# First experts' tiles inside the attention's block, the middle by groups of four tiles, another order in the second half

## The edit

The block `experts0` is gone. Its tiles, now 23, follow the attention inside `first_half`, with 3 buffers for weights, inputs and results instead of 6; inputs and results lie in the two `fill` buffers. A token's row in the slots now carries its number, and a tile's results are scattered by these numbers straight to the tokens' places in `tok0`, instead of being stored by slots and gathered later.

```diff
+        e_w = [sb(f"e_w{r}", [P, D["W"][0].shape[2]]) for r in range(e_ahead)]
+        e_x_in = [fill[0][:, 2 * r:2 * r + 2, :] for r in range(e_ahead)]
+        e_y_out = [fill[1][:, 2 * r:2 * r + 2, 0:P] for r in range(e_ahead)]
...
+        def e_load_w(sp, i):
+            r = i % e_ahead
+            e = sp.value_load(R.tile_expert[0:1, i:i + 1], min_val=0, max_val=E - 1)
+            wait_if(sp, s["e_down_ok"], i - e_ahead + 1)
+            wait_if(sp, s["e_y_ok"], i - e_ahead + 1)
+            sp.dma_start(e_w[r][:], D["W"][0][e, :, :]).then_inc(e_w_in[r], 16)
+            sp.dma_start(e_b_down[r][:], D["b2"][bass.ds(e, 1), :].to_broadcast([P, P])).then_inc(e_w_in[r], 16)
+
+        def e_load_x(sp, i):
+            r = i % e_ahead
+            wait_if(sp, R.arrived[r], 32 * (i // e_ahead))
...
+            sp.dma_start(e_x_in[r][:], D["slots0"][SLOTS * i:SLOTS * (i + 1), :].rearrange("(t p) d -> p t d", p=P)
+                         ).then_inc(e_x_ready[r], 16)
...
+            for i in range(e_ahead, e_tiles):
+                e_load_w(sp, i)
+                e_load_x(sp, i)
...
+        def e_turn(pe, i):
+            r = i % e_ahead
+            pe.wait_ge(e_x_ready[r], 16 * (i // e_ahead + 1))
+            wait_if(pe, s["e_x_ok"], i)
...
+        def e_tile(pe, i):
+            if i + 2 < e_tiles:
+                e_turn(pe, i + 2)
+            if i + 1 < e_tiles:
+                e_up(pe, i + 1)
+            e_down(pe, i)
...
+        def e_send(pool, i):
+            r = i % e_ahead
+            pool.wait_ge(s["e_y_ok"], i + 1)
+            for k in range(2):
+                pool.indirect_dma_start(D["tok0"], bass.IndirectOffsetOnAxis(
+                    ap=e_x_in[r][:, k, P:P + 1].bitcast(I32), axis=0), e_y_out[r][:, k, :], None
+                    ).then_inc(R.arrived[r], 16)
```

```diff
+                sp.dma_start(y[r][:], D["tok0"][GT * P * g:GT * P * (g + 1), :].rearrange("(t p) d -> p t d", p=P)
+                             ).then_inc(y_in[r], 16)
...
+            act.activation(y[r][:], y[r][:], ACT.Silu).then_inc(s["gate_ok"], 1)
...
+            pool.tensor_tensor(y[r][:], y[r][:], R.s[:, group(g), :], ALU.mult).then_inc(s["prod_ok"], 1)
...
+                dve.tensor_tensor(R.x[:, group(g), :], R.x[:, group(g), :], y[g % loaded][:], ALU.add
+                                  ).then_inc(s["x_ok"], 1)
```

```diff
-OF_DVE1 = tuple(range(6, B))
+OF_DVE1 = tuple(range(10, B))
...
-            attend(pe, first)
+            attend(pe, range(B))
...
-            attend(pe, rest)
+            sh_up(pe, late[0])
+            for i in late:
+                if i + 1 in late:
+                    sh_up(pe, i + 1)
+                sh_down(pe, i)
```

More of the change, by code:

```diff
@@ L82, in wait_if, with middle @@
         eng.wait_ge(sem, value)
-def route1(nc, R, f):
-    tag, tops, routed = "r1_", 2, ROUTED1
+def middle(nc, R, D, f):
+    tag, loaded = "m_", 4
     with ExitStack() as ctx:
@@ L93, in sb, with ps @@
             return ctx.enter_context(nc.sbuf_tensor(tag + name, shape, dt))
[L95 to L99, removed]
+        def ps(name):
+            return ctx.enter_context(nc.psum_tensor(tag + name, [P, 512], F32))
+        y = [sb(f"y{r}", [P, GT, P]) for r in range(loaded)]
+        stats, shift = sb("stats", [P, NT, 6]), sb("shift", [P, NT])
@@ L100, in route1 @@
+        best, first, pos_f = sb("best", [P, NT]), sb("first", [P, NT]), sb("pos_f", [P, NT])
+        hit, chosen, sel = (sb(name, [P, NT, E]) for name in ("hit", "chosen", "sel"))
         mask_bf = sb("mask_bf", [P, E, NT], BF16)
-        count, upto, slot = sb("count", [P, E, NT]), sb("upto", [P, E, NT]), sb("slot", [P, E, NT])
+        count, upto, slot = (sb(name, [P, E, NT]) for name in ("count", "upto", "slot"))
         over = sb("over", [P, E, B * S // SLOTS])
-        tiles, last, start = sb("tiles", [P, E]), sb("last", [P, E]), sb("start", [P, E])
@@ L111, in route1 @@
[L111 to L115, removed]
+        total, tiles, ends, start = (sb(name, [P, E]) for name in ("total", "tiles", "ends", "start"))
+        before, owner = sb("before", [P, ROUTED1, E]), sb("owner", [P, ROUTED1])
@@ new lines, in middle @@
+        lin, pre, hid = ([sb(f"{name}{u}", [P, 2 * SLOTS]) for u in range(2)] for name in ("lin", "pre", "hid"))
+        p_x = [ps(f"x{u}") for u in range(2)]
+        p_g = ps("g")
+        ph = [[ps(f"h{u}{n}") for n in range(2)] for u in range(2)]
+        s = {n: sem(tag + n) for n in (
+            "tables_in", "gate_ok", "prod_ok", "x_ok", "stats_ok", "mv_ok", "eps_ok", "rstd_ok", "shift_ok", "xn_ok",
+            "xn_dve", "turned", "xt_ok", "gated", "steps", "mask_ok", "ranked",
+            "up_ok", "read_ok", "hid_ok", "down_ok", "y_ok")}
@@ L116, in route1, with group, _ @@
+        y_in = [sem(f"{tag}y_in{r}") for r in range(loaded)]
         block = ctx.enter_context(nc.Block())
         per_tile = [P, NT, E]
+        own = range(SHARED0)
+        p_y = p_x
+        def group(g):
+            return slice(GT * g, GT * (g + 1))
+        @block.sync
+        def _(sp):
+            sem.clear_old(sp)
+            for g in range(NG):
+                r = g % loaded
+                wait_if(sp, s["x_ok"], g - loaded + 1)
+                sp.dma_start(y[r][:], D["tok0"][GT * P * g:GT * P * (g + 1), :].rearrange("(t p) d -> p t d", p=P)
+                             ).then_inc(y_in[r], 16)
+                if g == loaded - 1:
+                    sp.dma_start(f.w_sh[:], D["W"][1][E, :, :]).then_inc(s["tables_in"], 16)
+            sp.dma_start(f.cos_sin[:], D["cos_sin"]).then_inc(s["tables_in"], 16)
+            sp.dma_start(f.decay[:], D["decay"].rearrange("(t p) k -> p t k", p=P)).then_inc(s["tables_in"], 16)
+            sp.wait_ge(s["tables_in"], 48)
@@ new lines, in turn, with router @@
+        def turn(pe, g):
+            wait_if(pe, s["xt_ok"], g - 1)
+            pe.wait_ge(s["xn_ok"], GT * (g + 1))
+            for k in range(GT):
+                mm = pe.transpose(p_x[g % 2][:, k * P:(k + 1) * P], R.xn[:, GT * g + k, 0:P], R.ident[:])
+            mm.then_inc(s["turned"], 1)
+        def router(pe, g):
+            pe.wait_ge(s["xt_ok"], g + 1)
+            for t in range(GT * g, GT * (g + 1)):
+                mm = pe.matmul(p_g[:, E * t:E * (t + 1)], R.xt[:, P * t:P * (t + 1)], R.gate_w[1][:],
+                               start=True, stop=True)
+            mm.then_inc(s["gated"], 1)
@@ new lines, in rank, with up @@
+        def rank(pe):
+            pe.wait_ge(s["mask_ok"], 1)
+            flat = mask_bf[:].rearrange("p e t -> p (e t)")
+            pe.matmul(p_g[:, 0:E * NT], R.upper_bf[:], flat, start=True, stop=True)
+            pe.matmul(p_g[:, E * NT:2 * E * NT], R.ones_bf[:], flat, start=True, stop=True).then_inc(s["ranked"], 1)
+        def up(pe, i):
+            u = i % 2
+            if i == 0:
+                pe.wait_ge(s["tables_in"], 48)
+            wait_if(pe, s["read_ok"], 2 * (i - 1))
+            for c in range(4):
+                mm = pe.matmul(ph[u][c // 2][:, c % 2 * SLOTS:(c % 2 + 1) * SLOTS], f.w_sh[:, c * P:(c + 1) * P],
+                               R.xt[:, SLOTS * i:SLOTS * (i + 1)], start=True, stop=True)
+            mm.then_inc(s["up_ok"], 1)
@@ new lines, in down @@
+        def down(pe, i):
+            u = i % 2
+            wait_if(pe, s["y_ok"], i - 1)
+            pe.wait_ge(s["hid_ok"], i + 1)
+            for k in range(2):
+                for c in range(2):
+                    at = c * SLOTS + k * P
+                    mm = pe.matmul(p_y[u][:, k * P:(k + 1) * P], hid[u][:, at:at + P],
+                                   f.w_sh[:, (4 + c) * P:(5 + c) * P], start=(c == 0), stop=(c == 1))
+            mm.then_inc(s["down_ok"], 1)
+        @block.tensor
@@ new lines, in _, with gate @@
+        def _(pe):
+            for g in range(NG):
+                turn(pe, g)
+                if g:
+                    router(pe, g - 1)
+            router(pe, NG - 1)
+            up(pe, 0)
+            for i in own:
+                if i + 1 in own:
+                    up(pe, i + 1)
+                if i == 3:
+                    rank(pe)
+                down(pe, i)
+        def gate(act, g):
+            r = g % loaded
+            act.wait_ge(y_in[r], 16 * (g // loaded + 1))
+            act.activation(y[r][:], y[r][:], ACT.Silu).then_inc(s["gate_ok"], 1)
@@ new lines, in normalise, with copy_xt @@
+        def normalise(act, g):
+            act.wait_ge(s["shift_ok"], g + 1)
+            for t in range(GT * g, GT * (g + 1)):
+                act.activation(R.xn[:, t, 0:P], R.x[:, t, :], ACT.Identity, bias=shift[:, t:t + 1],
+                               scale=R.rstd[:, t:t + 1]).then_inc(s["xn_ok"], 1)
+        def copy_xt(act, g):
+            act.wait_ge(s["turned"], g + 1)
+            act.activation(R.xt[:, GT * P * g:GT * P * (g + 1)], p_x[g % 2][:], ACT.Copy).then_inc(s["xt_ok"], 1)
@@ new lines, in read_up, with read_y @@
+        def read_up(act, i):
+            u = i % 2
```

(305 more changed lines are left out.)

458 lines of the change are left out of this document (90 added, 368 removed).

## The program it belongs to

```python
x = L0_attn_x                                    # 16 x 256 x 128
xn = _layernorm(x)
s = _L0_attn_ref(xn, ...)                        # 16 heads, causal, relative bias, then layernorm
g = _silu(_L0_ffn_ref(xn, gate_W, gate_b, W1, b1, W2, b2))    # top 1 of 8 experts, 128-512-128, gelu
x = x + s * g
xn = _layernorm(x)
s = _L1_attn_ref(xn, W_Q, W_K, W_V)              # one head, rotary, decay
g = _silu(_L1_ffn_ref(xn, Wr, rb, W1, W2, W3, Ws1, Ws2, Ws3))  # top 2 of 8 experts and a shared one, 128-256-128
x = x + s * g
```

## Where the time went without the edit

| what | value |
|---|---|
| median of 3 runs | 796.54 us |
| profiled execution, its time / its span | 797.68 / 795.8 us |
| mean granted TensorE clock | 0.878 |
| busy: PE, DVE, ACT, POOL | 80%, 59%, 46%, 55% |
| first block's last work / first matmuls of `experts0` | about 333 / 349 us |
| end of `experts0`'s matmuls | 442.3 us |
| first gather of `combine0` | 445.8 us |
| first matmul of the second half | 530.05 us |
| first routed tile of the second half | 629.4 us |
| last routed matmul | 744.6 us |

### Profiler output for the unedited kernel

How to read it: one execution, slowest core, us unless ns; L and a number is a source line. 1 busy time by engine, 2 the same in 40 slices (tenths; PEclk the granted TensorE clock), 3 DMA queues, 4 the chain that set the end, 5 groups by cost and what they waited for, 6 DMA issues and landing times. The chain is left out here.

```text
span 795.8 us, 15774 instructions
## 1 busy us (share of the span) xinstructions
PE 639.0 (80%) x4820; PEld 528.0 (66%) x4820; DVE 469.6 (59%) x1927; ACT 365.6 (46%) x895; POOL 434.0 (55%) x529
## 2 busy tenths in 40 slices
PE   6888998999999988349999215959899799999830
PEld 4766666666666665239999204849799699999730
DVE  6497787777778776214444357554576233333596
ACT  6365776667677665224444222212255433333231
POOL 8355878777787777100000486127577356666534
PEclk9579999899999999759999655689999799999965
DMA  8584344344544330076774311024111268775353
GB/s 258 145 252 123 116 121 146 116 135 122 171 128 120 117 119 8 5 219 201 224 230 142 105 44 36 1 74 149 41 53 53 75 205 238 239 237 169 100 146 105
DMA packets 93391, 105.23 MB, mean 132 GB/s; under 512 B 9632, under 2 KB 74784, under 8 KB 93312
## 3 DMA queue, kind: packets, MB, share of 16 engines
q1 hardware_dynamic: 84272, 82.39, 35.1%
q0 software_dynamic: 7168, 16.14, 6.2%
q10 hardware_dynamic: 1872, 5.75, 1.9%
HBM read 69.78 MB, written 34.46 MB: 131 GB/s over the span
## 5 line engine op out<-in xcount | busy, mean ns | idle before, releaser
L1015 DVE CUSTOM_DVE_ANT_0 a_high<-a_p_s,a_bias_q 128x256 f32<-128x256 f32 x256 | 106.7, 417 | 54.6 <-PE a_p_s L774 52.8
L1224 POOL TENSOR_TENSOR a_high<-a_high,a_top 128x768 f32<-128x768 f32 x64 | 94.1, 1470 | 78.0 <-DVE a_top L1015 69.9
L935 ACT ACTIVATE a_prob<-a_p_t 128x384 f32<-128x384 f32 x192 | 93.3, 497 | 93.2 <-PE a_p_t L788 92.5
L1442 POOL DMA_INDIRECT tok<-h_y_out,h_x_in x78 | 74.9, 960 | 48.0 <-DVE h_y_out L1748 35.8
L484 POOL DMA_INDIRECT m_f<-slots_out,k_pos x32 | 30.9, 967 | 122.9 <-POOLq L262 113.8
L1435 POOL DMA_INDIRECT slots<-k_xn,k_pos x64 | 64.1, 1002 | 39.8 <-issue 13.4
L773 PE MATMUL a_p_s<-a_kst,a_qst 72*128 72x256 bf16 x256 | 74.0, 291 | 8.9 <-DVE a_top L1015 8.9
L786 PE MATMUL a_p_t<-k_ident,a_low 128*128 128x128 f32 x256 | 76.2, 298 | 2.9 <-ACT a_prob L935 0.8
L1525 PE MATMUL h_k<-h_x_t,h_w 128*128 128x256 f32 x312 | 75.8, 387 | 0.0
L1741 DVE TENSOR_TENSOR h_hid<-h_k,h_pre 128x512 f32<-128x512 f32 x39 | 27.0, 692 | 78.9 <-ACT h_pre L1653 78.9
L1015 DVE CUSTOM_DVE_ANT_0 a_low<-a_p_s,a_bias_q 128x128 f32<-128x128 f32 x256 | 73.2, 286 | 0.0
(11 more groups left out here) (231 smaller groups left out, 1610.4 us busy)
## 6 DMA issues: line engine op xcount, KB each, us to landing
h_w<-in_W SPq DMA_DIRECT2D x39, 384.0 KB, 3.3
e_w<-in_W SPq DMA_DIRECT2D x24, 514.0 KB, 3.5
a_kst<-parts SPq DMA_DIRECT2D x32, 288.0 KB
a_qst<-parts SPq DMA_DIRECT2D x32, 288.0 KB
parts<-a_part SPq DMA_DIRECT2D x32, 192.0 KB, 2.4
slots<-a_fill ACTq DMA_DIRECT2D x13, 432.0 KB, 5.7
h_x_in<-slots SPq DMA_DIRECT2D x39, 144.0 KB, 3.2
h_top<-tok SPq DMA_DIRECT2D x16, 256.0 KB, 3.4
```

What stands on the lines that cost most here:

```text
L935: act.activation(prob[m % 2][x][:], p_t[n % 2][:, 0:S + P], ACT.Exp).then_inc(s["prob_ok"], 1)
L1015: dve.tensor_tensor_reduce(out=out[:, x, :], in0=p_s[n % banks][:, cols], in1=bias_q[:, h, at], scale=1.0, scalar=-3.0e38, op0=ALU.add, op ...
L1224: pool.tensor_tensor(arg[:, 0:subtracted, :], arg[:, 0:subtracted, :], top[r][:, t, 0:subtracted].unsqueeze(2).to_broadcast([P, subtracted ...
L1442: pool.indirect_dma_start(D["tok1"], bass.IndirectOffsetOnAxis(ap=x_in[r][:, k, P:P + 1].bitcast(I32), axis=0), y_out[r][:, k, :], None).t ...
```

## On the chip

The edit cost 22.0% of the run time.

The changed kernel takes 972.2 us (median of 10 runs, 968.21 to 978.41) against 797.55 us for the kernel before in the same session: ratio 1.2198, 95% interval 1.2166 to 1.223. The profiled execution spans 968.3 us, 172.5 us more than before.

A forecast was written before the change was run, and what follows sets the result against it. The prediction took the exposed round trip in the first experts, with the lowered clock, to bound the kernel: 797 + 210 - 55 = 952 us. It forecast 950 us, range 885 to 1000.

The forecast's parts named there:

- The round trip on PE's path: First experts: result, two scatters, landing and input reload exposed on PE at twenty tiles, 7.4 us each, 148 us.
- The clock in the pauses: First experts: idle PE lowers the granted clock; PE work for 23 tiles takes about 160 us instead of 96.
- The idle turn between attention and experts, 16 us: Between attention and first experts: the idle turn falls away, a gain of about 16 us.
- The middle by groups of four, 25 us: Middle: tile-by-tile gathers become loads and operations of four tiles, gaining about 20 us, with shorter routing 5 more.
- The second half, 15 us: Second half: two shared tiles less and 6 DVE batches at the end instead of 10, gaining about 15 us, an estimate.
- that case: First experts: no round trip on PE's path, 4.0 us a tile kept, only gains left; kernel about 740 us.

## Looking back

### Why the prediction was right, and where its terms were off

The prediction said 950 us, in a range of 885 to 1000, and slower; 972.2 was measured. The cause that it named is the cause found: TensorE (PE) waits at nearly every tile of the first experts until the result before has been scattered and its input buffer loaded again, and of the 190.6 us by which that stage grew, 148.1 are these waits.

**The round trip on PE's path: right, and to the size.** An input buffer held the row numbers that the scatter of the same tile's results needs, there were three such buffers, and PE, which works in order, turned tile i+3 directly behind the down matmuls of tile i. The prediction added up 7.4 us a trip and 148 us for twenty tiles; PE waited 148.1 us ahead of these turns, 147.5 of them for the input load. Its parts were not all as forecast: in one trip of 7.68 us the result took 0.45 us, the start of the first scatter 0.28 (not in the sum), the second scatter came 1.26 us later, its issue and landing took 3.41 (3.55 in the sum) and the load 2.28. With six input buffers instead of three, loaded two tiles further ahead, the kernel took 784.98 us instead of 972.2 and that wait was 1.6 us: this is the main cause of the slowdown. With three buffers kept, and the turn only moved behind the next up and down, the kernel took 837.28 us in one run. The trip was as long there, but PE had work in front of the waiting turn, and the wait fell to 32.4 us. That the weights' three buffers were the bottleneck instead is refuted: without any reload of weights the kernel still took 952.56 us in one run.

**The clock in the pauses: right, and a little too dear.** The prediction gave a tile 6.5 to 8 us of PE work instead of 4.0. It was 6.3 us: 13.7 us from turn to turn (260.5 us from tile 3 to tile 22, over 19), less a pause of 7.4. The first matmuls behind a pause went at a granted clock of 0.50, the lower of the two levels, 1.2 GHz (3.62 us for a tile's up matmuls, which took 1.97 us where the clock stayed at 1.00), and within a tile the clock rose again (0.81 in the mean over the down matmuls, which took 2.38 us, against 1.95 there); the mean granted clock of the stage was 0.60 to 0.74. The Trainium skill, page "TensorE: Matmul & The Clock Gate", section "HAM oscillation — how this bites in real kernels", describes this same picture, a loop whose wait for DMA lets the clock fall again at every tile; the trace agrees, with a pause of 7.24 us and a slow start behind it. When the pause was filled with seven matmuls that nobody needs, the granted clock was 1.00 and the kernel took 926.76 us in one run: the clock was worth some 43 us of the loss (by the spans, 968.3 and 925.0; 41.4 of them lie in the stage). This is the term that was put too high: TensorE's time in the stage outside those waits was 138.6 us, where about 160 had been forecast, so the stage grew by 190.6 us, not by 210.

**The idle turn between attention and experts, 16 us: right about its place, wrong about the path.** It fell away in front of the experts (the first turn came 11.9 us earlier), but a joint of 19.1 us stands now between the experts' last matmul and the middle's first operation, where 3.6 us stood before. In it the last scatters have to be issued and land, and the next block has to start; the trace shows 5.4 us between ScalarE's start and SyncE's first load. What SyncE does in them was not tried; its first instructions in that block clear the semaphores of the block before.

**The middle by groups of four, 25 us: right in size.** From its first operation to the second half it took 60.3 us instead of 84.2 (63.3, counted from its first load). This is read from the traces; no run altered the middle alone.

**The second half, 15 us: wrong.** It took 267.9 us instead of 265.8, for two reasons that the traces show. Ahead of the first routed tile TensorE lost six shared tiles but got three batches of attention: its last matmul there ended 96.4 us after the start of the half, 98.8 before. GpSimd's scatters of the tokens, on which that tile's load waits, were hardly sooner done (the last one issued 93.6 us after the start, 94.8 before), so that stretch went from 99.4 to 98.2 us. And the last batches: VectorE got fewer, but GpSimd got ten, whose first product stood 14.87 us until VectorE had mixed, so that GpSimd ended last, at 959 us, where VectorE had ended its share near 952.

The mechanism was right, but that the sum came as near as 22 us is partly luck, since two errors cancel in part: a loss put 20 us too high and gains put 37 us too high (55 forecast; 11.9 + 8.4 - 2.2 = 18.1 us measured, with 8.4 what the middle and its joint gained together). Without the round trip on the path the same change is a small gain: 0.9854 of the time before, interval 0.9792 to 0.9915, with six input buffers. For that case the prediction had expected about 740 us; 784.98 was measured, so the gains fell short there as well.

### What to carry to other kernels

When a buffer is also read by the last step of its tile (here as the addresses of a scatter), its ring must be as deep as the whole trip from load to landing, not as the steps up to the matmuls; count in tiles how far ahead the in-order engine asks for it. If no room is left, put the waiting instruction behind all work that doesn't need it: moving one transposition took 132.8 us off. And before work is taken off an engine, look what is put in its place and what else ends at the same point: here three batches stood in for six shared tiles, and another engine's scatters ended as late as before.

### What was not expected of the hardware

A GpSimd product of two 128x256 float32 tiles took 14.87 us while VectorE issued `scalar_tensor_tensor` one after the other (the same to 0.01 us in all four altered kernels), and 0.90 us beside VectorE's plain products, which took 0.42 us alone and 0.94 us in this company. It ended at 943.60 us, 0.9 us after VectorE's mix. The Trainium skill, page "SBUF — State Buffer", section "SBUF: two separate sides", says that VectorE with two SBUF inputs and GpSimd exclude each other from a shared pair of ports, the loser blocking for the whole instruction. The trace agrees that GpSimd is blocked, but for some fifty VectorE instructions in a row, not for one. It is not so each time: in the kernel before, a GpSimd product of 128x512 took 1.31 us within a row of the same instructions, four of which then took 2.14 us instead of 1.13, and the next such product took 6.29 us.

Giving TensorE 19 times 6 us of useless work made the kernel 43 us faster (by the spans, in one run), with the granted clock at 1.00 where it had been 0.60 to 0.74.
